# Local attention between two expert layers: the coming sequence's products before or after the third round of scores

## What was changed

On TensorE, in each turn of the attention pipeline, the wait for `mt_ready` and `stage(i)` stand ahead of `round_three(i)`. On ScalarE, `stage(i)`, which copies what those products left out of PSUM, stands ahead of the second half of the exponentials, which waits for round three.

```diff
@@ -781,10 +781,10 @@
                     values(i - 2)
                 round_two(i)
                 router_part(i)
-                round_three(i)
                 if moved(i):
                     pe.wait_ge(mt_ready, i + 1)
                 stage(i)
+                round_three(i)
                 if blk(i - 2):
                     router_part_used(i)
                     to_tokens(i - 2)
@@ -958,10 +958,10 @@
                     probabilities(i - 1, 0).then_inc(p01_ready, 1)
                 if (g := group(i, -8)) is not None:
                     router_rows(GROUPS + g, M1, XNT[:, :])
+                stage(i)
                 if blk(i - 1):
                     act.wait_ge(r3_done, i + 2)
                     probabilities(i - 1, 1).then_inc(p23_ready, 1)
-                stage(i)
 
             act.wait_ge(w_loaded, 16 * WEIGHT_LOADS)
```

## The program it belongs to

```python
def _L0_attn_ref(x, Wq, bq, Wk, bk, Wv, bv, Wo, bo):
    ...
    q = x @ Wq.T + bq
    k = x @ Wk.T + bk
    v = x @ Wv.T + bv
    ...
    scores = jnp.einsum('bcqhd,bckhd->bchqk', qc, kc) * scale
    ...
    attn = jax.nn.softmax(scores, axis=-1)
    out = jnp.einsum('bchqk,bckhd->bcqhd', attn, vc).reshape(B, L, D)
    return out @ Wo.T + bo
...
x = x + 0.5 * _L0_ffn_ref(_layernorm(x, axis=-1), ...)
x = x + _L0_attn_ref(_layernorm(x, axis=-1), ...)
x = x + 0.5 * _L0_ffn_ref(_layernorm(x, axis=-1), ...)
```

## The kernel as it stood

| | |
|---|---|
| median of 3 runs | 745.45 us (745.11 to 747.66) |
| the profiled execution's own time | 737.11 us |
| its span in the trace | 735.2 us |
| TensorE busy | 547.2 us (74%) |
| VectorE busy | 427.1 us (58%) |
| ScalarE busy | 276.2 us (38%) |
| GpSimd busy | 364.2 us (50%) |
| maxima (`tensor_reduce`, 64 of them) | 78.2 us, 1222 ns each |
| TensorE busy in the 40 us from 300 on | 38.39 us, granted clock 1.00 |
| VectorE busy in the same 40 us | 29.30 us |

### One profiled run, no edit

How to read it: one execution, slowest core, us unless ns; L and a number is a source line. 1 busy time by engine, 2 the same in 40 slices (tenths; PEclk the granted TensorE clock), 3 DMA queues, 4 the chain that set the end, 5 groups by cost and what they waited for, 6 DMA issues and landing times.

```text
span 735.2 us, 20820 instructions
## 1 busy us (share of the span) xinstructions
PE 547.2 (74%) x7238; PEld 468.3 (64%) x7239; DVE 427.1 (58%) x1505; ACT 276.2 (38%) x627; POOL 364.2 (50%) x425
## 2 busy tenths in 40 slices
PE   1765477269989977999999898887642598998940
PEld 0543244168889865888878777776531587997840
DVE  6554344436566657668868776454245255665547
ACT  1322121123333323666747556463412133333314
POOL 8763721735556534234455565551516554555530
PEclk9996879579999976999999999999855699999985
DMA  9410100222222222111212111111002122222239
GB/s 279 144 41 22 54 20 14 61 57 82 72 74 80 73 65 72 48 30 46 54 47 65 31 39 32 38 32 31 27 4 69 55 73 69 82 72 75 79 103 272
DMA packets 60134, 49.34 MB, mean 67 GB/s; under 512 B 8736, under 2 KB 53536, under 8 KB 59936
## 3 DMA queue, kind: packets, MB, share of 16 engines
q1 hardware_dynamic: 51872, 31.51, 16.2%
q0 software_dynamic: 8192, 16.86, 6.5%
HBM read 23.55 MB, written 20.59 MB: 60 GB/s over the span
## 4 chain that ended last, share of the span: by engine, by line
PE 56%; DVE 13%; issue 11%; another core or an unknown queue 6%; DMA 4%; ACT 3%; SPq 3%; POOL 2%; DVEq 0%; POOLq 0%; ACTq 0%
PE PS L554 15%; PE PS L568 8%; PE PS L622 6%; PE PS L616 4%; PE PS L806 3%; DVE MB L1244 3%; DVE X L1216 3%; PE PS L770 3%; PE PS L543 2%; PE PS L522 2%; PE PS L612 2%; PE PS L816 1%; PE PS L704 1%; PE PS L725 1%
## 5 line engine op out<-in xcount | busy, mean ns | idle before, releaser
L424 POOL DMA_INDIRECT ys_rows<-YO,XS x136 | 131.2, 965 | 118.4 <-issue 61.1
L554 PE MATMUL PS<-XST,WG 128*128 128x128 f32 x1088 | 153.2, 285 | 4.9 <-DVE WG L1162 4.0
L408 POOL DMA_INDIRECT xs_rows<-XN,IDX x120 | 119.3, 994 | 63.4 <-issue 32.5
L554 PEld LDWEIGHTS PS<-XST,WG 128*128 128x128 f32 x1088 | 135.4, 196 | 12.8 <-ACT XST L874 5.7
L1153 DVE TENSOR_TENSOR AV<-PS,GA 128x256 f32<-128x256 f32 x136 | 57.7, 424 | 101.3 <-ACT GA L879 71.4
L1244 DVE TENSOR_REDUCE MB<-PS 128x8 f32<-128x1024 f32 x64 | 78.2, 1222 | 55.6 <-PE PS L612 47.7
L568 PE MATMUL PS<-EXP,AV 128*128 x544 | 84.9, 279 | 11.4 <-DVE AV L1153 10.4
L879 ACT ACTIVATE GA<-PS 128x256 f32<-128x256 f32 x136 | 52.5, 386 | 102.9 <-PE PS L554 69.0
L616 PE MATMUL PS<-QM,K 32*128 32x128 f32 x1024 | 79.3, 290 | 10.4 <-DVE MB L1244 5.4
L568 PEld LDWEIGHTS PS<-EXP,AV 128*128 128x128 f32 x544 | 72.2, 193 | 13.8 <-issue 13.8
L903 ACT ACTIVATE PT<-PS 128x1024 f32<-128x1024 f32 x64 | 64.4, 1024 | 38.5 <-PE PS L612 19.2
(11 more groups left out here) (171 smaller groups left out, 912.5 us busy)
## 6 DMA issues: line engine op xcount, KB each, us to landing
XS<-xs_rows SPq DMA_DIRECT2D x136, 64.5 KB
VM<-VM SPq DMA_DIRECT2D x32, 128.0 KB, 2.3
XN<-ys_rows SPq DMA_DIRECT2D x16, 256.0 KB, 5.1
YG<-ys_rows SPq DMA_DIRECT2D x14, 256.0 KB, 2.8
EXP<-experts SPq DMA_DIRECT2D x1, 3072.0 KB, 11.2
ys_rows<-YO,XS POOLq DMA_INDIRECT x136
X<-x SPq DMA_DIRECT2D x4, 512.0 KB, 6.3
xs_rows<-XN,IDX POOLq DMA_INDIRECT x120
```

The source lines that it names most:

```text
L408: pool.indirect_dma_start(xs, bass.IndirectOffsetOnAxis(ap=IDX[:, place, c, i:i + 1], axis=0), XN[:, c, place, i, :], None).then_inc(scatt ...
L424: pool.indirect_dma_start(ys, bass.IndirectOffsetOnAxis(ap=XS[:, r, D:D + 1].bitcast(U32), axis=0), YO[:, r, :], None).then_inc(ys_out[r], 16)
L554: ins = pe.matmul(HPS[r % 2][:, c * P:(c + 1) * P], WG[r % 2][:, c * P:(c + 1) * P], XST[r % 2][:, :], start=True, stop=True)
```

## Timing with the edit

The kernel now needs 4.1% more time.

| | before | changed |
|---|---|---|
| median of 10 runs each | 744.88 us (741.52 to 748.45) | 774.82 us (771.31 to 779.61) |
| profiled execution, own time | 737.11 us | 774.21 us |
| its span | 735.2 us | 772.3 us |
| TensorE busy | 547.2 us | 555.7 us |
| VectorE busy | 427.1 us | 423.6 us |

The changed kernel is slower by 29.9 us; the ratio is 1.0407 with a 95% interval of 1.0374 to 1.0439. The forecast was 760 us with a range up to 769, so the direction held and the size was off by half. Some executions fall into a slower state with a lower granted clock, whatever the kernel, and the ratios and the medians of the kernel before that stand with the experiments leave these out.

A forecast was written before the change was run, and what follows sets the result against it. TensorE, nearly full, was taken as the bound, with slack about nil in the loop from round three to round one. 22 blocks times 0.8 us, 17.6 us, less some 3 us, gave about 15 us more: 760 us, range 750 to 769.

The forecast's parts named there:

- The direction and the mechanism: Attention, round three to round one: filler moved ahead helps almost nothing, leaves the maxima uncovered; slower, chance 0.88.
- the sum: Attention pipeline: 22 blocks times 0.8 us, 17.6 us, less some 3 us, about 15 us more.
- the 3 us: Attention pipeline: part of the 17.6 us loss that other waits were to take up, some 3 us.
- The size per turn: End of round three in each block: later by 0.77 to 0.97 us, reckoned as 0.8 us.
- The number of turns: Of 29 blocks with such a stage, about a quarter hide the delay behind late VectorE sums; 22 blocks counted.
- 0.90 us: Block near 382 us: value products to maxima, taken as an estimate of how much later round three ends.
- a single wait of 0.2 us: TensorE before round three: the one wait for maxima that the move could remove, 0.2 us in all.
- The rival named in the forecast: VectorE late in most blocks hides round three's later end, earlier queries shorten masking's path; 744 us; within half a per cent 0.08.

## Afterwards

### Why it became slower, and why by more than forecast

**The cause.** TensorE may begin round one only when VectorE has reduced what round three left in the two shared banks, and that takes 1.37 us from the start of the maxima. In the kernel before, the coming sequence's products and the transposes back to tokens stood in that gap and all but covered it: in a quiet turn (one that nothing else holds up) 0.15 us of idle time remained after value products and none over 0.1 us after query and key products. The change took the larger of the two fillers out. In the changed kernel TensorE stands idle at least 0.84 us ahead of round one in each of turns 3 to 30, and its waits for the maxima there sum to 37.7 us in 29 places, against 5.4 us in 9. What moved to the other side of round three covers nothing there, because TensorE hardly ever waited at that place. With the move made on TensorE alone the quiet turns had exactly the lengths of the full change, 7.28 and 7.50 us, and the kernel took 1.0308 times the kernel before; with ScalarE's copies moved alone it took 1.0028 times. With only the query and key products moved, the quiet turns that hold them grew and the others did not, and the kernel took 1.0233 times the kernel before, where the full change took 1.0429 times on the same chip. Shortening the reduction by 0.54 us in the changed kernel took 0.53 us off each quiet turn, against 0.23 and 0.03 us in the kernel before. (In whole executions that contrast drowns: 13.05 us against 9 us, with an interval from 2 to 16.)

**The direction and the mechanism: right.** The forecast said that the filler is worth next to nothing ahead of round three and is fully used behind it, that slack there is about nil, and that the maxima and the next round one move with the end of round three. The quiet turns show all of that.

**The step that failed: the sum.** The forecast reckoned 22 turns at 0.8 us each, less 3 us. Both factors were too small, and the 3 us were not there to take off. The turns with such products are 29, 15 of one kind and 14 of the other; at the growth of the quiet turns, 1.05 and 1.25 us, they make 33.25 us, beside 29.9 us measured.

**The size per turn: 0.8 us forecast, 1.05 and 1.25 us measured.** Quiet turns grew from 6.23 to 7.28 us and from 6.25 to 7.50 us. One part is the time that the moved work takes between two rounds: 0.86 us for the value products and transposes (327.17 to 328.03), 1.06 us for query and key products (319.69 to 320.75 in the changed kernel). In their old place they held TensorE for 0.77 us (323.13 to 323.90) and 0.97 us, so the forecast's 0.8 us was also a size for the shorter kind only. The other part is about 0.2 us that the forecast had not counted: rounds two and three, which use strips of 32 rows, used to follow each other and took 1.99 us together (321.14 to 323.13); parted by full-array products they take 1.10 and 1.11 us, 2.21 in all. The sums are 1.08 and 1.28 us. In the turn with value products, the stretch from the end of round three to round one is 0.03 us shorter (1.50 us from 329.14 to 330.64, 1.53 us from 323.13 to 324.66), and that gives the 1.05 us measured. The Trainium skill's page "TensorEngine Tiling (Array Packing)", section "Key Properties", says: "Changing tiling mode (not just tile) drains the TensorE". The change adds a pair of such switches in each turn, and the 0.22 us agrees with that, though no run here isolated it.

**The number of turns: 22 forecast, all 29 paid.** The forecast let about a quarter of the turns go free, because VectorE comes late there anyway with sums of expert results. Up to the twelfth turn, such turns lost less but still lost: the fifth grew by 0.39 us (6.89 to 7.28), the sixth by 0.50 us, the ninth to eleventh by 0.67 to 0.97 us. VectorE, late by less than 1 us, hides only that much of a delay of 1.05 or 1.25 us, and the remainder is paid. From the second to the twelfth turn the sum grew from 72.49 to 82.42 us, 0.90 us a turn. Spread over 29 turns, the 29.9 us are 1.03 us a turn, against 15 us over 29, 0.52 us a turn, in the forecast.

**What stays open: the later turns.** In the profiles 35.7 of the 37.1 us lie between the first and the last L712 (the small product that marks each turn), and 25.4 of them in turns 13 to 30 (149.47 to 174.84 us), which hold the parts of the routing. Over 18 turns that is 1.4 us a turn, more than the lost cover of a quiet turn explains. Two other things are in these turns. One is a late signal after round three, told in the last section. The other is TensorE's granted clock (PEclk, the last figure but two), which the profiles show over 334 to 530 us first before, then after the change:

```profile
334.00:530.00 196.00, 175.34 (x3851) 148.18 (x3847) 128.38 (x446) 110.53 (x194) 97.78 (x136) 0.99 0.15 41
334.00:530.00 196.00, 163.89 (x3424) 134.75 (x3419) 117.89 (x399) 101.39 (x182) 91.05 (x130) 0.96 0.13 36
```

In turns 3 to 30 the changed kernel spent 23.8 us at half of full speed (1.2 GHz), in five stretches of 3.4 us and one of 6.8 us, and the kernel before 3.4 us. One of the stretches runs from 433.5 to 436.9 us:

```profile
433.67 1.20 PE L693 MATMUL PS<-WV,XAT 128*128 128x128 f32 x4
...
435.23 0.58 PE L622 MATMUL PS<-MOP,PICKS 32*128 32x128 f32 x2
...
437.13 0.66 PE L725 MATMUL PS<-CN,PVS 128*128 128x128 f32 x4
```

The value products and transposes took 1.56 us there instead of 0.86, and round three 1.90 us instead of 1.11. Half speed can cost at most half of the time spent at it, so an estimate from these stretches (23.8 less 3.4 us, halved) is at most 10.2 us of the 37.1. They belong to single executions more than to the order: the same turns held 17.2 us at half speed in a second profile of the changed kernel, 10.3 us with TensorE's half alone and 20.5 us with ScalarE's half alone, which was no slower than the kernel before. All quiet turns compared here ran at full speed, so the cause stated above owes nothing to the clock. How the loss of the later turns divides isn't settled.

**Two rows misread.** The forecast took 0.90 us, from the start of the value products to the start of the maxima around 382 us, as a measure of the moved work. It isn't one: the products start when round three ends, and the maxima should start at nearly the same moment. In a quiet turn the distance is 0.16 us (323.13 to 323.29). The row came from a turn in which the end of round three reached VectorE late, and its number was near the true length by chance. The forecast also named a single wait of 0.2 us as all that round three waits for the maxima. In the first turn round three begins with another line, L612, and TensorE waited 4.06 us there. The change saved nothing by it: TensorE then waited 3.30 us for ScalarE at the transposes (L699), and the turn went from 11.12 to 11.50 us.

**The rival named in the forecast**, that VectorE is late in most turns and hides the delay, falls with the same waits: were VectorE bound by its own work, the wait before round one could not have risen to 0.85 us in turn after turn while its own idle time before the maxima rose from 55.6 to 94.4 us.

### What to carry to other kernels

When an engine alternates between producing into a buffer and waiting for a reader to free it, independent work belongs behind the producer's last write, in the reader's time, and not ahead of it; compare the reader's way (here 1.37 us) with what stands in the gap before moving anything. If the gap is just covered, all that is moved out is paid in every turn, and a bottleneck elsewhere forgives only as much as it is itself late. Size the moved piece in a quiet turn, and add what the neighbours lose when they no longer follow each other.

### What the runs showed that was not expected

In some of the turns that hold a part of the routing, both readers of round three start about 1 us later than elsewhere, in both orders but not in the same turns. The changed kernel at 378 us:

```profile
377.78 0.65 PE L725 MATMUL PS<-CN,PVS 128*128 128x128 f32 x4
378.87 1.02 ACT L903 ACTIVATE PT<-PS 128x1024 f32<-128x1024 f32 x1 [1.43 <-PE PS L612]
378.87 1.23 DVE L1244 TENSOR_REDUCE MB<-PS 128x8 f32<-128x1024 f32 x1 [1.90 <-PE PS L612]
...
380.24 0.38 PE L616 MATMUL PS<-QM,K 32*128 32x128 f32 x2 [1.80 <-DVE MB L1244]
```

Both engines were idle and start at the same moment, 1.09 us after TensorE's next work (L725) began; in a quiet turn it is 0.13 us (329.14 to 329.27). In the kernel before, the thirteenth turn had 0.14 us at this place and the changed kernel 1.09 us, and the turn grew from 8.06 to 10.24 us with the clock at full speed in both. What holds the signal back was not tried and stays open.

Turns with routing also differ between executions of one order: the nineteenth took 11.14 us in one profile of the changed kernel and 8.72 us in the other, while quiet turns repeat to 0.01 us. In the nineteenth the signal was not late (437.13 to 437.27 us). The first profile spent 3.4 us of it at half of full speed, the second 1.5 us, and the products named above took 1.49 us longer for that. So a turn's granted clock has to be read before two profiles of it are compared.
